# First norm before the rest of the prologue, partition vectors as one load, later bias split and number scatters

### Which function is being tuned?

```python
x = x + 0.5 * experts(layernorm(x))          # gate softmax, top 2 of 8, y = x @ We[e].T + be[e]
x = x + splat_attention(layernorm(x))        # softmax attention, 16 heads, and 64 Gaussian splats
x = x + 0.5 * experts(layernorm(x))
x = x + 0.5 * routed_ffn(layernorm(x))       # light for all; heavy for the 1024 tokens that a
x = x + state_space(layernorm(x))            #   50-step routing of x @ routing_token picks
x = x + 0.5 * routed_ffn(layernorm(x))
```

### What does the change do?

The eight vectors that lie on partitions are laid out on the host as one array `columns` of 128 rows and 156 numbers, and one transfer loads them. The first layer norm stands directly behind the constants; the rest of the prologue's VectorE, ScalarE and TensorE work comes behind it, still ahead of the barrier. The bias split moves from the prologue into the first expert stage, behind the first job of expert 1, and works in WBIGH; its store and the load of its result follow it there. In the last routed stage the token numbers of tiles 0 to 7 are scattered behind the loads of the first heavy weights (W1), those of tiles 8 to 15 between the loads of the second (W2). The diff, without the lists of inputs and semaphores and the old tiles:

```diff
+COLUMNS = (("L1_ffn_b1_heavy", 32), ("L1_ffn_b1_light", 4), ("L1_ffn_gamma_light", 8), ("L1_ffn_gamma_heavy", 8),
+           ("L1_attn_in_b", 16), ("L1_attn_conv_b", 16), ("L1_attn_conv_w", 64), ("L0_attn_bg", 8))
+NCOL = sum(n for _, n in COLUMNS)
...
+    m.COLS = sb("COLS", [128, NCOL])
+    m.B1HC, m.B1LC = m.COLS[:, 0:32], m.COLS[:, 32:36]
+    m.GAML, m.GAMH = m.COLS[:, 36:44], m.COLS[:, 44:52]
+    m.INBC, m.CBC = m.COLS[:, 52:68], m.COLS[:, 68:84]
+    m.CONVW = m.COLS[:, 84:148].rearrange("p (c k) -> p c k", c=16)
+    m.BGC = m.COLS[:, 148:156]
...
-    for n, (dst, src) in enumerate((
-            (m.B1HC, H["L1_ffn_b1_heavy"].rearrange("(c p) -> p c", p=128)),
-            (m.B1LC, H["L1_ffn_b1_light"].rearrange("(c p) -> p c", p=128)),
-            (m.GAML, H["L1_ffn_gamma_light"].rearrange("(c p) -> p c", p=128)),
-            (m.GAMH, H["L1_ffn_gamma_heavy"].rearrange("(c p) -> p c", p=128)),
-            (m.INBC, H["L1_attn_in_b"].rearrange("(c p) -> p c", p=128)),
-            (m.CBC, H["L1_attn_conv_b"].rearrange("(c p) -> p c", p=128)),
-            (m.CONVW, H["L1_attn_conv_w"].rearrange("(c p) one k -> p c (one k)", p=128)))):
-        ev.inc(y.dma_start(out=dst[:], in_=src, allow_slow_non_contiguous=True), "pl_col", n, 16)
-    ev.inc(y.dma_start(out=m.BGC[:], in_=H["L0_attn_bg"].rearrange("(c p) -> p c", p=128),
-                       allow_slow_non_contiguous=True), "pl_col", 8, 16)
+    ev.inc(y.dma_start(out=m.COLS[:], in_=H["columns"][:, :]), "pl_col", 8, 16)
     ev.inc(y.dma_start(out=m.RTB, in_=row(H["L1_ffn_routing_token"]).to_broadcast([128, D])), "pl_col", 9, 16)
-    y.wait_ge(*ev.at("pl_col", 9))
     BEF, BEB, PART = bias_split_views(m)
     y.wait_ge(*ev.at("pl_zrow", "be"))
     for j in range(3):
         for i in range(3):
             ev.inc(y.dma_start(out=BEF[32 * j + 8 * i:32 * j + 8 * i + 8, :], in_=H["L0_ffn_be"][:, :]),
                    "pl_be", 3 * j + i, 16)
+
+
+def bias_store_sync(y, m, ev):
     y.wait_ge(*ev.at("pl_bes", 0))
-    ev.inc(y.dma_start(out=m.be96_h[:, :], in_=BEB), "pl_st", 1, 16)
-    y.wait_ge(*ev.at("pl_st", 1))
+    ev.inc(y.dma_start(out=m.be96_h[:, :], in_=bias_split_views(m)[1]), "pl_st", 1, 16)
...
 def bias_split_views(m):
-    return m.LNXP[0:96, 2048:4096].bitcast(F32), m.LNXP[0:96, 4096:5120], m.LNXP[0:96, 5120:6144]
+    flat = m.WBIGH.rearrange("p ic f -> p (ic f)")
+    return flat[0:96, 0:2048].bitcast(F32), flat[0:96, 2048:3072], flat[0:96, 3072:4096]
...
 def prologue_pe(t, m, ev):
-    t.wait_ge(*ev.at("c_gp", "consts"))
     t.wait_ge(*ev.at("pl_s2", 0))
     ev.inc(t.transpose(m.ps[5][0:1, 0:64], m.TOTR[:], m.IDF[0:64, 0:64]), "pl_s2t", 0)
...
     v.memset(m.RST[:, :, 0:1], 0.0)
+
+
+def prologue_rest_dve(v, m, ev):
     v.wait_ge(*ev.at("pl_col", 9))
     v.reduce_sum(out=m.SRTB[:], in_=m.RTB, axis=AX.X)
     v.tensor_scalar(out=m.BGC[:], in0=m.BGC[:], scalar1=0.5, scalar2=None, op0=ALU.mult)
...
-    ev.inc(g.dma_start(out=BE, in_=m.be96_h[:, :]), "moe_be", k, 16)
     for e in range(1, NE):
+        if e == 3:
+            if k == (0, 0):
+                g.wait_ge(*ev.at("pl_st", 1))
+            ev.inc(g.dma_start(out=BE, in_=m.be96_h[:, :]), "moe_be", k, 16)
         if e >= 3:
             g.wait_ge(*ev.at("moe_mm", (k, JOB_AT[e - 3, NT - 1])))
         ev.inc(g.dma_start(out=W[(e + 2) % 3], in_=m.H["L0_ffn_We"][e]), f"moe_w{(e + 2) % 3}", (k, e), 16)
...
         if i == 2:
             moe_split_dve(v, m, ev, k)
+        if k == (0, 0) and i == NT:
+            bias_split_dve(v, m, ev)
...
-    if k[1] == 1:
-        g.wait_ge(*ev.at("f_sel", (k, 3)))
-        scatter_numbers(g, m, ev, k, range(8))
     for hc in range(4, 32):
         g.wait_ge(*ev.at("f_m1", (k, hc - 4)))
         ev.inc(g.dma_start(out=W1[:, hc % 4, :, :], in_=m.w1pk_h[hc].rearrange("p (ic f) -> p ic f", ic=IC)),
                f"wslot_a{hc % 4}", (k, hc), 16)
     if k[1] == 1:
-        scatter_numbers(g, m, ev, k, range(8, NT))
+        scatter_numbers(g, m, ev, k, range(8))
     for j in range(4, 32):
         g.wait_ge(*(ev.at("f_m2", (k, j - 4)) if j != 19 else ev.at("f_ob", (k, 0, 7))))
         ev.inc(g.dma_start(out=W2[:, j % 4, :, :], in_=m.w2hp_h[j].rearrange("p (j f) -> p j f", j=2)),
                f"wslot_b{j % 4}", (k, j), 16)
+        if k[1] == 1 and j in (7, 13):
+            scatter_numbers(g, m, ev, k, range(8, 12) if j == 7 else range(12, NT))
...
         attn_first_weights(nc.gpsimd, m, ev, b)
+        if b == 0:
+            bias_store_sync(nc.sync, m, ev)
         park_sync(nc.sync, m, ev, b)
...
         prologue_sync(nc.sync, m, ev)
         prologue_pool(nc.gpsimd, m, ev)
         prologue_dve(nc.vector, m, ev, nc)
-        prologue_act(nc.scalar, m, ev)
-        prologue_pe(nc.tensor, m, ev)
-        bias_split_dve(nc.vector, m, ev)
-        mixer_weights_dve(nc.vector, m, ev)
         moe_first_weights(nc.gpsimd, m, ev, (0, 0))
         loaded_ln_dve(nc.vector, m, ev, 0)
         loaded_ln_act(nc.scalar, m, ev, 0)
+        nc.tensor.wait_ge(*ev.at("c_gp", "consts"))
         loaded_ln_pe(nc.tensor, m, ev, 0)
+        prologue_rest_dve(nc.vector, m, ev)
+        mixer_weights_dve(nc.vector, m, ev)
+        prologue_act(nc.scalar, m, ev)
+        prologue_pe(nc.tensor, m, ev)
         barrier(nc, ev, "prologue")
...
+def columns(host):
+
+    parts = [host[n].reshape(-1, 128, 4 if n == "L1_attn_conv_w" else 1) for n, _ in COLUMNS]
+    return np.ascontiguousarray(np.concatenate(
+        [w.transpose(1, 0, 2).reshape(128, n) for w, (_, n) in zip(parts, COLUMNS)], axis=1))
```

More of the change, by code:

```diff
@@ L21 @@
 C_ROUTE = 0.1 * math.log(8.0)
+COLUMNS = (("L1_ffn_b1_heavy", 32), ("L1_ffn_b1_light", 4), ("L1_ffn_gamma_light", 8), ("L1_ffn_gamma_heavy", 8),
+           ("L1_attn_in_b", 16), ("L1_attn_conv_b", 16), ("L1_attn_conv_w", 64), ("L0_attn_bg", 8))
+NCOL = sum(n for _, n in COLUMNS)
 INPUTS = [
+    ("columns", (128, NCOL)),
     ("L0_attn_x", (NB, T, D)),
@@ L30 @@
     ("L0_attn_Wd", (128, 4, D)), ("L0_attn_bd", (D,)),
-    ("L0_attn_Wg", (8, 128, IC, 128)), ("L0_attn_bg", (D,)),
+    ("L0_attn_Wg", (8, 128, IC, 128)),
     ("L0_ffn_Wg", (D, NE)), ("L0_ffn_bg", (NE,)),
     ("L0_ffn_We", (NE, 128, IC, D)), ("L0_ffn_be", (NE, D)),
-    ("L1_attn_in_w", (16, 128, IC, 128)), ("L1_attn_in_b", (2 * D,)),
-    ("L1_attn_conv_w", (2 * D, 1, 4)), ("L1_attn_conv_b", (2 * D,)),
+    ("L1_attn_in_w", (16, 128, IC, 128)),
     ("L1_attn_xp_w", (128, 16, 32)), ("L1_attn_xp_b", (32,)),
     ("L1_attn_out_w", (D, 16)), ("L1_attn_out_b", (D,)),
-    ("L1_ffn_routing_token", (D,)), ("L1_ffn_gamma_light", (D,)),
-    ("L1_ffn_w1_light", (D, 512)), ("L1_ffn_b1_light", (512,)),
+    ("L1_ffn_routing_token", (D,)),
+    ("L1_ffn_w1_light", (D, 512)),
     ("L1_ffn_w2_light", (512, D)), ("L1_ffn_b2_light", (D,)),
-    ("L1_ffn_gamma_heavy", (D,)), ("L1_ffn_w1_heavy", (32, 128, IC, 128)),
-    ("L1_ffn_b1_heavy", (4096,)), ("L1_ffn_w2_heavy", (32, 128, D)),
+    ("L1_ffn_w1_heavy", (32, 128, IC, 128)),
+    ("L1_ffn_w2_heavy", (32, 128, D)),
     ("L1_ffn_b2_heavy", (D,)),
@@ L57 @@
     "wslot_a0", "wslot_a1", "wslot_a2", "wslot_a3", "wslot_b0", "wslot_b1", "wslot_b2", "wslot_b3", "f_slot",
[L58 to L61, removed]
+    "f_scat", "f_m1", "f_m2", "f_ob", "f_yst", "f_acc", "f_back0", "f_back2", "f_back3", "f_ids", "f_back4",
+    "f_back5", "f_back6", "f_back7", "f_idx", "f_yev_a", "f_yev_v", "f_sel", "f_idl", "f_put", "f_bc", "f_m2l",
+    "f_h1", "f_m1l", "f_selt_a", "f_selt_v", "f_selm", "f_hh", "f_u", "f_e", "f_ln", "m_ow", "m_hm", "m_xm", "m_raw",
+    "m_dg", "m_sil", "m_cm", "m_oacc", "m_ys", "m_om", "m_owt", "m_owc", "m_xp", "m_keep", "m_ea", "m_ab",
 ]
@@ L162, in make_memory @@
     m.BLK = sb("BLK", [128, 128], BF16)
-    m.BGC = sb("BGC", [128, IC])
     m.MX = sb("MX", [128, 12])
@@ L168, in make_memory @@
     m.ONESB = sb("ONESB", [128, 1], BF16)
[L169 to L172, removed]
     m.RLN = sb("RLN", [128, NT])
@@ L212, in make_memory @@
     m.XPBROW = sb("XPBROW", [1, 80], BF16)
-    m.CONVW = sb("CONVW", [128, 16, 4])
-    m.INBC = sb("INBC", [128, 16])
-    m.CBC = sb("CBC", [128, 16])
+    m.COLS = sb("COLS", [128, NCOL])
[4 more added lines that the diff above has]
+    m.BGC = m.COLS[:, 148:156]
     m.PS = ctx.enter_context(nc.psum_tensor("ps", [128, 4096], F32))
@@ L2267 @@
     host = {k: np.asarray(v, dtype=np.float32) for k, v in inputs.items()}
-    shared = {k: weight_layout(k, w) for k, w in host.items() if k != "L0_attn_x"}
+    in_columns = [n for n, _ in COLUMNS]
+    shared = {k: weight_layout(k, w) for k, w in host.items() if k != "L0_attn_x" and k not in in_columns}
+    shared["columns"] = columns(host)
     shared["splat_positions_t"] = np.ascontiguousarray(
```

### What does the profiler show before the change?

How to read it: one execution, slowest core, us unless ns; L and a number is a source line. 1 busy time by engine, 2 the same in 40 slices (tenths; PEclk the granted TensorE clock), 3 DMA queues, 4 the chain that set the end, 5 groups by cost and what they waited for, 6 DMA issues and landing times.

```text
span 6072.9 us, 72212 instructions; the slowest of 8 cores (6056.6 to 6072.9 us)
## 1 busy us (share of the span) xinstructions
PE 5343.1 (88%) x25569; PEld 2257.1 (37%) x25569; DVE 2569.9 (42%) x5096; ACT 1978.3 (33%) x2143; POOL 651.4 (11%) x886
## 2 busy tenths in 40 slices
PE   3999899888999797967999979998889998979587
PEld 1444322333444343433444433223234443434233
DVE  4435355556444711353134353555564364023600
ACT  2002177776100320451110025777740022235220
POOL 1100011000001014011210000100000011140122
PEclk9999899999999798987999989999989997989699
DMA  5851166201221024215452113550121211242153
GB/s 114 107 80 35 27 101 104 48 10 44 44 42 32 15 77 110 47 35 130 110 82 36 31 42 65 101 98 13 20 58 28 42 18 52 76 90 38 37 122 77
DMA packets 134057, 370.14 MB, mean 61 GB/s; under 512 B 40437, under 2 KB 46901, under 8 KB 125392
## 3 DMA queue, kind: packets, MB, share of 16 engines
q0 software_dynamic: 97328, 297.04, 27.3%
q1 hardware_dynamic: 36384, 68.48, 4.2%
HBM read 525.02 MB, written 75.71 MB: 99 GB/s over the span
## 4 chain that ended last, share of the span: by engine, by line
PE 72%; DVE 13%; issue 6%; ACT 4%; DMA 2%; SPq 1%; DVEq 1%; another core or an unknown queue 0%; POOL 0%; POOLq 0%; ACTq 0%
PE ps L651 27%; PE ps L1606 7%; PE ps L1592 7%; PE ps L820 4%; PE ps L1878 3%; PE ps L984 3%; PE ps L998 2%; PE ps L999 2%; PE ps L1541 2%; PE ps L1889 2%; ACT SCR L1037 2%; PE ps L893 2%; PE ps L838 2%; PE ps L850 1%; PE ps L1009 1%
## 5 line engine op out<-in xcount | busy, mean ns | idle before, releaser
L651 PE MATMUL ps<-SCRB,LNXT 128*128 128x512 bf16 x5120 | 1124.7, 379 | 0.0
L725 DVE SCALAR_TENSOR_TENSOR X<-ps,G,X 128x1024 f32<-128x1024 f32 x512 | 657.0, 1283 | 909.2 <-PE ps L651 908.0
L651 PEld LDWEIGHTS ps<-SCRB,LNXT 128*128 128x128 bf16 x5120 | 498.4, 98 | 592.4
L651 PE MATMUL ps<-LNXP,LNXT 128*128 128x512 bf16 x3072 | 674.4, 383 | 0.0
L1037 ACT ACTIVATE SCR<-ps,NEGM 128x1024 bf16<-128x1024 f32 x512 | 544.6, 1113 | 203.7 <-PE ps L985 202.9
L1592 PE MATMUL ps<-LNXP,WBIGH 128*128 128x512 bf16 x2048 | 450.8, 383 | 18.1 <-DMA WBIGH<-w1pk_scr 13.4
L651 PEld LDWEIGHTS ps<-LNXP,LNXT 128*128 128x128 bf16 x3072 | 302.6, 99 | 368.6 <-issue 12.4
L1037 ACT ACTIVATE X<-ps,NEGM 128x1024 bf16<-128x1024 f32 x256 | 285.6, 1116 | 139.4 <-PE ps L985 138.5
L820 PE MATMUL ps<-LNXT,POOLC 128*128 128x512 bf16 x1024 | 289.5, 406 | 26.2 <-DVE MX L1060 25.9
L1592 PEld LDWEIGHTS ps<-LNXP,WBIGH 128*128 128x128 bf16 x2048 | 201.7, 99 | 266.1 <-issue 30.8
L1037 ACT ACTIVATE INFLTM<-ps,NEGM 128x1024 bf16<-128x1024 f32 x256 | 284.5, 1111 | 0.0
(11 more groups left out here) (421 smaller groups left out, 7047.1 us busy)
## 6 DMA issues: line engine op xcount, KB each, us to landing
WBIGH<-L_attn_Wt POOLq DMA_DIRECT2D x128, 512.0 KB, 5.2
SCRB<-L_ffn_We POOLq DMA_DIRECT2D x20, 2048.0 KB, 16.4
WBIGH<-w1pk_scr POOLq DMA_DIRECT2D x128, 256.0 KB, 2.9
INFL<-w2hp_scr POOLq DMA_DIRECT2D x128, 256.0 KB, 3.0
LNXP<-L_ffn_We POOLq DMA_DIRECT2D x11, 2048.0 KB, 15.1
X<-L_attn_x SPq DMA_DIRECT2D x8, 2048.0 KB, 33.5
WBIGH<-L_attn_in_w POOLq DMA_DIRECT2D x64, 256.0 KB, 3.5
out<-X SPq DMA_DIRECT2D x8, 2048.0 KB, 47.5
```

Of the source, the lines that this page charges most:

```text
L651: mm = t_.matmul(pair[:, ts(half, 512)], m.LNXT[:, ic, ts(t)], W[(e + 2) % 3][:, ic, ts(half, 512)], start=(ic == 0), stop=(ic == IC - 1))
L725: ev.inc(v.scalar_tensor_tensor(out=x, in0=pair, scalar=m.G05[:, t, e:e + 1], in1=x, op0=ALU.mult, op1=ALU.add), "moe_acc", (k, i))
```

### How long did it take before?

| | |
|---|---|
| time, median of 3 runs | 6106.42 us (6084.51 to 6147.72) |
| time of the profiled execution | 6074.64 us |
| its span on the slowest core | 6072.9 us |
| spans of the 8 cores | 6056.6 to 6072.9 us |
| mean granted TensorE clock, slowest core | 0.938 of full speed |
| TensorE matmul busy | 5343.1 us (88%) |
| VectorE / ScalarE / GpSimd busy | 2569.9 (42%) / 1978.3 (33%) / 651.4 us (11%) |
| chain that ended last | PE 72%, DVE 13%, issue 6%, ACT 4%, DMA 2% |

### What did the forecast say?

The prediction took the prologue, where TensorE waits behind the norm, as the place of the gain: 63 us, less at most 1 us for the split, plus 3 and minus 1 us for the scatters, about 64 us; predicted 6042 us, range 6005 to 6075.

### What happened to the run time?

Faster: a run takes 1.1% less time than it did.

The changed kernel takes 6027.61 us (median of 5 runs), the kernel before 6106.42 us; the ratio is 0.9888, with a 95% interval of 0.985 to 0.9926, so the change saves 45 to 92 us. In some executions of every kernel here one half of the chip ran slowed down; the ratios leave these out, and of the one profile that fell into one, that of the split put back, only cores 4 to 7 are used. The three times of the changed kernel that its ratio uses lie between 6024.55 and 6027.61 us. The span of the profiled execution is 6022.9 us on the slowest core, 6072.9 us before. The mean of the eight spans, of one execution each, is the better measure here: 6010.0 us against 6063.6 us, 53.6 us less. The granted clocks of the cores are 0.937 to 0.941, and were 0.938 to 0.941.

What follows compares the result with a forecast made beforehand.

Steps and rivals of the forecast that it cites:

- one step: Prologue: the norm, begun when X's first part lands at about 13 us, ends near 52 us, about 67 us earlier.
- one term: Prologue: 63 us left from the norm's earlier end, about 67 us, after about 4 us put back.
- What was put back behind the norm: Prologue: VectorE's work between 66.62 us and the split now follows the norm; about 4 us of 5.9 us put back.
- The bias split costs its stage next to nothing: First expert stage: the split, under 9 us, is covered by three PSUM pairs of about three jobs; costs at most 1 us.
- The scatters' term: Last routed stages: 3 us credited for the scatters' departure from the first loads, 1 us charged for their place among later ones.
- The way to a slower kernel: TensorE's mean clock falling from 0.938 to 0.92: matmuls some 100 us longer, time about 6145 us; slower given 0.03.
- The large term: Prologue: the early norm, less the work put back behind it, leaves 63 us saved.

### Why was the prediction right?

**The main cause: the first norm no longer waits for the rest of the prologue.** The forecast was 6042 us, and 6027.61 us was measured, a ratio of 0.9888 (0.985 to 0.9926) to the kernel before. It rested on one step: a norm that begins when the first part of X lands, at about 13 us, ends near 52 us, and the first expert matmul starts 63 us earlier. Measured: the norm began at 12.2 us, its last copy started at 51.95 us, and the first expert matmul moved from 125.0 to 64.8 us in the mean of the eight cores, 60.2 us; the mean span became 53.6 us shorter. Half of the move is the norm's place itself: with the norm put back behind the rest, and nothing else, the first expert matmul came 31.1 us later. That time saved ahead of the first expert matmul goes into the end almost one for one is cleanest in the kernel with the scatters alone put back: there the heavy network's matmuls take what they took before (493.1 against 492.3 us in the two last routed stages), the first expert matmul starts 61.5 us earlier than in the kernel before, and the mean span is 66.0 us shorter.

**Three parts were shown, each by undoing it, and they make most of these 60 us.** With the norm put back behind the rest, the first expert matmul came 31.1 us later; with the eight strided loads in place of the one, 13.3 us later; with the bias split back in the prologue, 8.1 us later. That is 52.5 us; parts undone one at a time need not add up, and the other 7.7 us are not assigned. The time of the whole kernel shows none of the three by itself: among kernels with the late scatters the matmuls of the heavy network alone differ by 26.5 us (485.9 to 512.4 us). The forecast had these as one term and did not name the load of the vectors as a condition. It was one: behind the eight loads the routing token landed at 66.0 us, in the changed kernel at 52.7 us, just as the norm ended (both on core 2). An early norm alone would have waited for it. The number of transfer packets fell from 134057 to 120248, 13809 fewer. The eight vectors hold 92 columns of 128 single numbers and 16 times 128 groups of four, 13824 pieces in all, nearly the same number. The Trainium skill, "DMA: Bandwidth & Descriptors", section "Rules for kernel authors", says that a strided last dimension becomes one descriptor per element and that it should be laid out contiguously; the packets counted here agree.

**What was put back behind the norm was sized right.** The forecast gave 4 us; the rest ran from 52.81 us to the first gate matmul at 57.6 us, 4.8 us.

**The bias split costs its stage next to nothing, as forecast (at most 1 us).** Three PSUM pairs carried TensorE through its 8.4 us (126.85 to 135.23 us). The timeline of TensorE in the changed kernel (start, duration, engine, line, what, idle time ahead and its releaser):

```profile
121.93 13.98 PE L652 MATMUL ps<-SCRB,LNXT 128*128 128x512 bf16 x64
136.70 5.56 PE L652 MATMUL ps<-SCRB,LNXT 128*128 128x512 bf16 x25 [0.79 <-DVE X L726]
```

The first row holds four jobs, the one behind which VectorE begins the split and the three that the PSUM pairs cover; the next job waited 0.79 us.

**The scatters' term was the step that failed.** In the last routed stage of each sequence the scatters of token numbers left the loads of the heavy network's first weights (W1) and came to stand among those of its second (W2). The forecast credited 3 us for the one, with the page's 13.4 us of W1 waits in view, and charged 1 us for the other. Both were far too small. In the two stages the phases of the W1 matmuls became 15.3 and 14.0 us shorter, and those of the W2 matmuls 26.8 and 13.5 us longer (means of the eight cores). The page describes the slowest core, and that core had the smallest waits of all in sum: 5.2 and 8.2 us in the two stages, where core 1 had 19.8 and 18.1 us. Line L1592 of the kernel before in the first of the stages, on core 1 (idle time ahead, us, times):

```profile
L1592 PE MATMUL ps<-LNXP,WBIGH x512: 377/379/631, 2809.3 to 2941.7; 128*128 128x512 bf16 x171
...
  DMA WBIGH<-w1pk_scr: 19.8, 1
```

A charge of 1 us would fit the scatters' issue, about 1 us each on GpSimd. What matters is how long a load behind them takes to land. The changed kernel's chain at that point, core 2 (start, duration, what):

```profile
2889.35 0.54 POOL INFL L1386
2890.20 1.01 POOL idsel_scr L1416
2891.51 0.81 POOL idsel_scr L1416
2892.84 0.97 POOL idsel_scr L1416
2894.12 0.97 POOL idsel_scr L1416
2895.09 21.30 DMA INFL<-w2hp_scr
2916.53 9.21 PE ps L1608 x32
...
2932.57 23.54 DMA INFL<-w2hp_scr
```

A load with a median of 3.0 us in the kernel before took 21.30 us behind four scatters, and 23.54 us behind the next four; three slots of 16 matmuls, 3.5 us each, cannot cover that. And a wait costs more than its length. TensorE's timeline there, core 2 (start, duration, engine, line, what, idle time ahead and its releaser):

```profile
2874.83 27.80 PE L1608 MATMUL ps<-INFL,LNXT 128*128 128x512 bf16 x128
2916.53 23.02 PE L1608 MATMUL ps<-INFL,SCRB 128*128 128x512 bf16 x96 [13.90 <-DMA INFL<-w2hp_scr]
2956.25 9.81 PE L1608 MATMUL ps<-INFL,SCRB 128*128 128x512 bf16 x32 [16.70 <-DMA INFL<-w2hp_scr]
```

At the pace of the first row the 96 matmuls would take 20.85 us and the 32 would take 6.95 us; they took 2.2 and 2.9 us more. The granted clock was 1.00 of full speed ahead of the waits, and 0.76 and 0.71 in the first 9 to 10 us behind them: while TensorE waited 13.9 and 16.7 us it had fallen to the lower of its two levels, 1.2 instead of 2.4 GHz. The forecast's charge had neither the waits nor this. With the scatters put back alone, the W2 phases were 114.8 and 114.5 us again, and the W1 phases 131.4 and 132.4 us. With the scatters moved alone in the kernel before, the ratio was 1.0 (0.9964 to 1.0036). So this part moved waits from W1 to W2; in the changed kernel's profile it cost 11 us net, in other kernels it lay between 6 us gained and 20 us lost, and its true net stays open.

**The way to a slower kernel did not come.** It was a mean granted clock of 0.92. The clocks were 0.937 to 0.941 after and 0.938 to 0.941 before, so nothing was given back there.

**Why the total fits all the same, in part by luck.** The forecast's saving was 63 - 1 + 2 = 64 us. The profiles have 60.2 us from the prologue, 11.0 us lost at the scatters (26.8 + 13.5 - 15.3 - 14.0) and 4.5 us gained in stages that the change does not touch, together 53.6 us; the timed ratio stands for 45 to 92 us. The large term was right, and the failed one was small beside it. The medians differ by 78.8 us, and no profile explains the 25 us over 53.6: the times of the kernel before spread from 6084.51 to 6147.72 us here, and in a later comparison from 6071.97 to 6087.71 us. That 6027.61 us came within 15 us of the forecast is in that part luck.

### What carries over to other kernels?

Before the first matmul, an engine's instruction order is a chain of its own: put the work that the first stage needs directly behind the data that it needs, and let constants, slow vectors and later stages' preparations follow; then look at which late transfer has become the next limit. Size a wait that depends on transfers on all cores, since the page's core need not be the typical one, and take a load's time to landing behind what stands ahead of it in its queue rather than its issue time. When a small transfer is moved out of one stream of loads into another, ask what slack the new place has: here some 10 us of it stood against more than 20 us.

### What was not expected of the hardware?

Four scatters of 128 numbers of 4 bytes hold up the loads behind them on the same queue for some 20 us, although they move almost nothing. The transfers of core 2 of the changed kernel from 2885 to 2917 us, in 40 equal slices of 0.8 us (busy share of the 16 transfer engines in tenths, and GB/s; a packet, one piece of a transfer, counts in full in the slice in which it starts):

```profile
DMA  5377200630000090000000000003599933241799
GB/s 67 123 277 215 97 0 0 220 108 0 1 1 0 1 82 0 0 0 0 0 0 0 0 0 0 0 0 10 10 26 31 31 10 18 23 26 18 146 156 213
```

The scatters were issued from 2890.20 us, and the first load behind them at 2895.09 us. From about 2897 us no packet starts for some 10 us, with loads waiting behind the scatters all the while; then for 8 us a few start, 10 to 31 GB/s of them, and only then the full rate is back. The zeros are not an idle stretch. The packets that started from 2896 to 2897 us, ahead of it:

```profile
DMA packets 16, 0.07 MB, mean 66 GB/s; under 512 B 0, under 2 KB 0, under 8 KB 16
...
q0 software_dynamic: 16, 0.07, 1377.6%
```

These 16 packets of about 4 KB took 13.8 times what the 16 engines have in 1 us, so 13.8 us each in the mean, where the 134 packets from 2886 to 2888 us took 66.6% of the engines' time, 0.16 us each. So it is not bandwidth that the loads wait for: the first packets behind the scatters hold the engines for over 10 us. Why these take so long no run here shows. A load that comes later waits less: in the kernel before, on core 7, the first W2 load behind eight scatters was issued 11.8 us after the last of them and landed in 6.9 us, and TensorE did not wait for it.

Of the six W2 loads issued in this window, two ahead of the scatters and four behind, the time to landing, which the trace has for three, was in the view of tile INFL:

```profile
DMA to landing us min/median/max: 3.5/21.3/21.6
```

The Trainium skill, "DMA: Bandwidth & Descriptors", section "Two DMAs through the same engine are not ordered", says that descriptors of one queue start in order on an engine. The trace agrees as far as it goes: the load with 3.5 us was issued ahead of the scatters, and the one directly behind them took 21.3 us.

The second surprise is the spread between cores that run the same program: in the kernel with the norm put back, VectorE had its routing token at 41.59 us on one core and at 53.97 us on another, for the same transfer issued in the same order. A forecast from one core's landing time was 6 us off the mean for that reason.
